# The routed feed-forward's loop over blocks: a block's result taken one step earlier, implied waits left out, the expert's digit read a block ahead

### What is the reference?

```python
logits = flat @ router_w.T                       # flat: 2048 tokens x 64
probs = softmax(logits); topk_probs, topk_idx = top_k(probs, 2)
topk_probs = topk_probs / (sum(topk_probs) + 1e-09)
h1 = einsum('nc,ehc->neh', flat, w1)             # 8 experts, 682 hidden (padded to 768)
h3 = einsum('nc,ehc->neh', flat, w3)
h = silu(h1) * h3
y = einsum('neh,ech->nec', h, w2)
out = einsum('ne,nec->nc', gates, y)
```

### What was edited?

VectorE takes the result of block b-2 in step b between the two halves, where it took that of block b-3 at the start of step b; ScalarE's multiply for it moves from the end of the step to between its halves. Waits that follow from others are left out, on TensorE three per block, on ScalarE and VectorE some more. The digit of the next block's expert is made a register value in the middle of the second hidden half, where the expression was used at the first weight of the block.

```diff
@@ -813,23 +813,27 @@
                 expert, word = {}, [0]
 
                 def transposes(b):
                     pe.wait_ge(gathered[b % 4], 16 * (b // 4 + 1))
-                    if b >= 2:
-                        pe.wait_ge(xb_rdy, b - 1)
                     dst = bank(4 + b % 2).bitcast(F16)
                     for s in range(2):
                         mm = pe.transpose(dst[:, s * P:(s + 1) * P], xg[b % 4][:, s * P:(s + 1) * P], ident[:])
                     mm.then_inc(tp_rdy, 1)
                     if b % 8 == 0:
                         word[0] = pe.value_load(word_i[:, b // 8:b // 8 + 1], min_val=0, max_val=8 ** 8 - 1)
-                    expert[b] = word[0] // 8 ** (b % 8) % 8
+                def number(b):
+                    expert[b] = pe.snap(word[0] // 8 ** (b % 8) % 8, min_val=0, max_val=7)
 
                 def hidden(b, half):
-                    if half == 0:
-                        pe.wait_ge(xb_rdy, b + 1)
                     if b:
                         pe.wait_ge(gg_rdy, 2 * b + half - 1)
+                    elif half == 0:
+                        pe.wait_ge(xb_rdy, 1)
                     for w in range(2):
+                        if half and w and b + 1 < NBLK:
+                            number(b + 1)
                         for c in range(3):
                             wt = W13[:, bass.ds(expert[b], 1), w, (3 * half + c) * P:(3 * half + c + 1) * P]
                             for i in range(2):
@@ -838,9 +842,8 @@
                     mm.then_inc(hh_rdy, 1)
 
                 def outputs(b, half):
                     pe.wait_ge(gg_lo, 2 * b + half + 1)
-                    if half == 0 and b >= 2:
-                        pe.wait_ge(ys_rdy, b - 1)
                     n, o = 2 * (b % 2) + half, bank(6 + b % 2)
                     for c in range(3):
                         wt = W2[:, bass.ds(expert[b], 1), 3 * half + c, :, :].rearrange("p a s n -> p (a s n)")
@@ -850,6 +853,7 @@
                     mm.then_inc(yy_used, 1)
 
                 transposes(0)
+                number(0)
                 for b in range(NBLK + 2):
                     if b + 1 < NBLK:
                         transposes(b + 1)
@@ -1023,8 +1027,6 @@
                 def high(b, odd, half):
 
                     act.wait_ge(gg_rdy, 2 * b + half + 1)
-                    if not (isinstance(b, int) and b < 2):
-                        act.wait_ge(yy_used, 2 * b + half - 3)
                     act.copy(fh[2 * odd + half], f32[half]).then_inc(gg_hi, 1)
 
                 def outputs(b, u4, turn):
@@ -1037,16 +1039,15 @@
 
                 def step(b, u4, turn):
                     for half in range(2):
                         act.wait_ge(hh_rdy, 2 * b + half + 1)
-                        if not (isinstance(b, int) and b == 0):
-                            act.wait_ge(gg_rdy, 2 * b + half - 1)
                         act.activation(s32[half], bank(half)[:, 0:HALF], ACT.Silu).then_inc(s_rdy, 1)
                         if half:
                             high(b, u4 % 2, 0)
                         elif not (isinstance(b, int) and b == 0):
                             high(b - 1, (u4 + 1) % 2, 1)
-                    if not (isinstance(b, int) and b < 2):
-                        outputs(b - 2, (u4 + 2) % 4, turn if u4 >= 2 else turn - 1)
+                        if half == 0 and not (isinstance(b, int) and b < 2):
+                            outputs(b - 2, (u4 + 2) % 4, turn if u4 >= 2 else turn - 1)
 
 
                 act.activation(scratch[:], scratch[:], ACT.Silu)
@@ -1475,15 +1476,13 @@
 
                 def columns(b, odd):
 
                     dve.wait_ge(tp_rdy, b + 1)
-                    if not (isinstance(b, int) and b < 2):
-                        dve.wait_ge(hh_rdy, 2 * b - 2)
                     dve.tensor_copy(xb[odd], bank(4 + odd).bitcast(F16)[:, 0:256]).then_inc(xb_rdy, 1)
 
                 def low(b, odd, half):
                     dve.wait_ge(gg_hi, 2 * b + half + 1)
-                    if not (isinstance(b, int) and b < 2):
-                        dve.wait_ge(yy_used, 2 * b + half - 3)
                     n = 2 * odd + half
                     dve.tensor_tensor(fl[n], f32[half], fh[n], ALU.subtract).then_inc(gg_lo, 1)
 
@@ -1494,8 +1493,6 @@
 
                 def step(b, u4, is_last=False):
                     odd = u4 % 2
-                    if not (isinstance(b, int) and b < 3):
-                        outputs(b - 3, (u4 + 1) % 4)
                     if not is_last:
                         columns(b + 1, 1 - odd)
                     for half in range(2):
@@ -1507,6 +1504,8 @@
                             low(b, odd, 0)
                         elif not (isinstance(b, int) and b == 0):
                             low(b - 1, 1 - odd, 1)
+                        if half == 0 and not (isinstance(b, int) and b < 2):
+                            outputs(b - 2, (u4 + 2) % 4)
 
                 columns(0, 0)
                 for b in range(4):
@@ -1517,7 +1516,7 @@
                 for b in range(NBLK // 4 * 4, NBLK):
                     step(b, b % 4, is_last=(b == NBLK - 1))
                 low(NBLK - 1, (NBLK - 1) % 2, 1)
-                for b in (NBLK - 3, NBLK - 2, NBLK - 1):
+                for b in (NBLK - 2, NBLK - 1):
                     outputs(b, b % 4)
                 for q in range(4):
                     cols = slice(4 * q, 4 * q + 4)
```

### What does the profiler show before the change?

How to read it: one execution, slowest core, us unless ns; L and a number is a source line. 1 busy time by engine, 2 the same in 40 slices (tenths; PEclk the granted TensorE clock), 3 DMA queues, 4 the chain that set the end, 5 groups by cost and what they waited for, 6 DMA issues and landing times.

```text
span 423.1 us, 13743 instructions
## 1 busy us (share of the span) xinstructions
PE 301.0 (71%) x5349; PEld 202.8 (48%) x5349; DVE 283.7 (67%) x590; ACT 218.6 (52%) x426; POOL 169.6 (40%) x128
## 2 busy tenths in 40 slices
PE   0369979989647699762857804165999999999950
PEld 0356657455434122212757703133777777777740
DVE  2873955599985535759240397952888888887853
ACT  3646627667434577535552436000767676676740
POOL 5200082267210456499200040005366666666540
PEclk9999989999955599995559976555999999999985
DMA  4105649340034799400002502001011111111004
GB/s 148 46 4 121 139 149 193 114 152 5 5 115 159 273 398 412 159 2 0 2 2 66 220 0 99 0 0 32 25 35 36 39 33 37 33 39 32 32 14 152
DMA packets 31178, 37.20 MB, mean 88 GB/s; under 512 B 20964, under 2 KB 23524, under 8 KB 29716
## 3 DMA queue, kind: packets, MB, share of 16 engines
q1 hardware_dynamic: 28628, 32.55, 23.6%
q0 software_dynamic: 2496, 3.84, 3.0%
HBM read 29.33 MB, written 7.14 MB: 86 GB/s over the span
## 4 chain that ended last, share of the span: by engine, by line
PE 35%; DVE 12%; issue 4%; ACT 2%; DMA 2%; POOL 1%; SPq 1%; DVEq 0%; POOLq 0%; ACTq 0%
PE ps L836 16%; PE ps L848 5%; PE ps L747 2%; PE ps L804 2%; PE ps L760 2%; DVE arena L1167 1%; PE ps L849 1%; DVE arena L1186 1%; PE ps L821 1%; ACT arena L1004 1%; PE ps L438 1%; PE ps L731 1%; PE ps L780 1%; PE ps L722 1%; DVE arena L1449 1%
## 5 line engine op out<-in xcount | busy, mean ns | idle before, releaser
L836 PE MATMUL ps<-arena 128*128 128x128 f16 x936 | 74.6, 226 | 5.1 <-DVE arena L1505 2.8
L1043 ACT ACTIVATE arena<-ps 128x384 f32<-128x384 f32 x78 | 38.2, 490 | 66.4 <-PE ps L836 66.4
L836 PEld LDWEIGHTS ps<-arena 128*128 x936 | 54.5, 99 | 19.5 <-issue 12.4
L1132 POOL DMA_INDIRECT arena<-rows_x,arena x39 | 38.0, 973 | 52.8 <-DVE arena L1464 40.6
L1505 DVE TENSOR_TENSOR arena<-ps,arena 128x384 f32<-128x384 f32 x78 | 43.5, 558 | 20.1 <-ACT arena L1043 15.8
L1144 POOL DMA_INDIRECT parts<-arena x39 | 38.4, 984 | 35.2 <-DVE arena L1492 32.8
L1091 POOL TENSOR_TENSOR arena<-arena 128x1024 f32<-128x1024 f32 x8 | 23.1, 2910 | 55.9 <-DMA arena<-c_dram 55.9
L1488 DVE TENSOR_TENSOR arena<-arena 128x384 f16<-128x384 f32 x78 | 42.8, 549 | 0.1
L1112 POOL TENSOR_TENSOR arena<-arena 64x768 f16<-64x768 f32 x16 | 26.3, 1641 | 39.6 <-ACT arena L972 39.6
L848 PE MATMUL ps<-arena 128*128 x234 | 38.2, 228 | 2.0 <-DVE arena L1492 1.6
L1028 ACT CAST arena<-arena 128x384 f16<-128x384 f32 x78 | 39.2, 503 | 0.0
(11 more groups left out here) (207 smaller groups left out, 623.9 us busy)
## 6 DMA issues: line engine op xcount, KB each, us to landing
arena<-in_wc SPq DMA_DIRECT2D x8, 1024.0 KB, 8.0
arena<-in_w SPq DMA_DIRECT2D x16, 384.0 KB, 5.6
c_dram<-arena SPq DMA_DIRECT2D x32, 128.0 KB, 2.8
arena<-c_dram SPq DMA_DIRECT2D x16, 256.0 KB, 4.6
arena<-in_w SPq DMA_DIRECT2D x1, 1536.0 KB, 8.6
arena<-in_numbers SPq DMA_DIRECT2D x1, 1024.0 KB, 9.6
rows_x<-arena SPq DMA_DIRECT2D x1, 1024.0 KB, 3.9
arena<-parts SPq DMA_DIRECT2D x8, 128.0 KB, 2.5
```

What stands on the lines that cost most here:

```text
L836: mm = pe.matmul(bank(2 * w + half)[:, c * P:(c + 1) * P], wt.rearrange("p a n -> p (a n)"), xb[b % 2][:, i * P:(i + 1) * P], start=(i == ...
L1043: act.activation(s32[half], bank(half)[:, 0:HALF], ACT.Silu).then_inc(s_rdy, 1)
L1132: pool.indirect_dma_start(xg[b % 4], None, rows_x, bass.IndirectOffsetOnAxis(ap=row_i[:, b:b + 1], axis=0)).then_inc(gathered[b % 4], 16)
```

### How long did it take before?

| | |
|---|---|
| time, median of 3 (lowest to highest) | 426.8 us (424.53 to 426.81) |
| profiled execution: span | 423.1 us |
| TensorE busy, of the span | 301.0 us (71%) |
| VectorE busy | 283.7 us (67%) |
| ScalarE busy | 218.6 us (52%) |
| GpSimd busy | 169.6 us (40%) |
| first hidden matmul of the loop | 293.35 us |
| last scatter starts | 411.68 us |
| TensorE busy and granted clock, 340 to 360 us | 19.40 of 20 us, 1.00 |
| VectorE, ScalarE, GpSimd busy there | 17.17, 13.98, 13.12 us |

### What was predicted before the run?

TensorE's sequencer queue, with no time over, was taken as the bound. Saving 123 ns a block over 37 blocks (4.6 us) and 1.6 us at the end: 426.8 - 4.6 - 1.6 = 420.6, stated as 421.0 us, range 417.5 to 425.0.

### What happened to the run time?

New time over old: 0.9678, so faster.

The changed kernel takes 412.31 us (median of 4 runs, 411.03 to 413.73) against 426.74 us before: a ratio of 0.9678, 95% interval [0.9633, 0.9723], that is 13.7 us less, more than twice the 5.8 us that were forecast. The profiled execution has a span of 411.5 us, where it was 423.1.

A forecast was written before the change was run, and what follows sets the result against it.

The forecast's parts named there:

- TensorE's sequencer is the bound, not data: In the loop, most of TensorE's idle time is issue, not a wait for data; its sequencer has no time over.
- Three waits of 51 ns each, 153 ns a block: Three separate wait instructions (lines 818, 831, 843) leave TensorE's queue, each saving 51 ns per block, over 37 blocks.
- The digit's operation is moved, and costs 30 ns more: The digit's operation, up to 166 ns, moves into the second half at about its old cost, plus some 30 ns.
- The last blocks give 1.6 us: At the end, the last scatter, held by block 36's landing, can start at about 410.1 us, not 411.68: 1.6 us less.
- The stall of 1.59 us on TensorE: In the last blocks of the kernel before, TensorE idles 1.59 us until VectorE has taken block 36's result.
- The result's new place does no harm, and the waits dropped on ScalarE and VectorE lie off the path: VectorE's extra 0.28 us before the second half's product leaves 0.6 us slack; dropped waits of 17 to 40 ns gain nothing.

### Why the prediction had the direction right and the size wrong

The kernel became faster by 13.7 us (ratio 0.9678, interval 0.9633 to 0.9723; 412.31 us), and 421.0 us with a range of 417.5 to 425.0 was forecast. The main cause is the three wait instructions per block that left TensorE's sequencer queue. With these three put back and everything else as changed, the kernel took 424.44 us, where the kernel before took 425.35 us beside it, and its loop 113.00 us, as before (112.69); without them the loop takes 101.47 us. That is 11.2 us of the 12.8 us that can be placed in the traces.

- "TensorE's sequencer is the bound, not data": right. Of the idle time ahead of TensorE's weight loads between 300 and 400 us, 12.2 us in 43 gaps were called issue before, and 6.7 us in 22 gaps after. TensorE's busy time stayed at 19.4 to 19.5 of 20 us at a granted clock of 1.00 while the matmuls in it went from 266 to 294. A wait instruction added on a value reached long before lengthened the loop by 3.12 us. (The 53 ns that the forecast gave for a pair of load and matmul without a register operation is 55 ns in the trace; no term of its sum hangs on it.)
- "Three waits of 51 ns each, 153 ns a block": this is the step that failed. The length of the wait's own row was taken for what it costs. Start to start it takes 105 ns of the queue, and the loop gave 11.22 us for 112 waits, 100 ns each. Two of the three taken out of the kernel before gave 111 ns each (417.61 us against 425.35); one put back into the changed kernel cost 84 ns (415.53 us); one added at a place where it waits for nothing cost 80 ns (417.25 us against 413.51). The trace of the kernel before held the hint: between the loads of the second hidden half and of the outputs the spacing was 234 ns with one wait of 51 ns in it and no other operation out of the usual, and the forecast didn't account for that gap (128 ns without the wait).
- "The digit's operation is moved, and costs 30 ns more": wrong in both. It isn't moved: a register operation of up to 166 ns still stands at the first weight of a block. With the digit as a bare expression in the old place the kernel took 412.01 us, the same. The 1.1 us that the forecast charged for it was never paid. What changed, and by the waits alone, is when it runs: with no wait standing around the transposes it starts ahead of their loads and is partly covered by them.
- "The last blocks give 1.6 us": right, to the tenth. From the last hidden matmul to the last scatter it was 5.83 us and is 4.22; with the three waits put back it was 4.21, and with two waits taken out of the kernel before it stayed 5.84. So TensorE's waits have no part in it. The forecast's path is in the traces too: the last scatter was held by the landing of block 36's, which with the result taken a step earlier is complete 0.8 us before GpSimd is free, and it now starts 0.30 us behind block 37's. The stall of 1.59 us on TensorE is gone (0.82 us on another operand is left). The waits dropped on ScalarE and VectorE weren't put back alone, so that they have no share in the 1.6 us is argued, not shown.
- "The result's new place does no harm, and the waits dropped on ScalarE and VectorE lie off the path": right. The product that the second half needs ends 0.46 us before it is needed (median 0.45, never under 0.33 us), where 0.6 us was forecast, and with TensorE's waits back the loop is 0.3 us longer than before, not shorter. Nor do they give anything with two of the three waits out of TensorE's queue: from the kernel before without two of the three waits (loop 104.35 us) to the changed one (101.47 us) it is 78 ns for each third wait, no more than such a wait costs.
- The earlier result does have an indirect share. It makes the wait for the result follow from another; with the result taken later, leaving this wait out would be a race, so that this part wasn't tried alone.

In the sum: the traces place 12.8 us where the forecast's terms gave 6.2. Of the 6.6 us between them, 5.5 are the waits (11.2 us at 100 ns each, where 5.7 us were put at 51 ns each), and 1.1 are the charge for the digit. Why a wait costs 78 ns at one place and 111 ns at others was only followed in part. A remainder of 0.9 us between the traces (12.8) and the ratio (13.7) is within the interval and isn't explained.

### What carries over to other kernels?

Where the sequencer feeds an engine with no time over, price an instruction that stands in its queue by the distance from its start to the next one's start (105 ns here), not by its own row (51 ns); what came off the loop was 78 to 111 ns each. In this program the first wait at a place rides on the instruction behind it, and one added so cost nothing; the second, on another semaphore, becomes an instruction: so order the other engines' work so that one wait implies the others. And read from the compiled program whether a value "computed earlier" really moved, before counting on it.

### What did the runs show of the hardware?

A wait instruction on TensorE's queue whose value was reached long before takes as much queue time as one on a value of the block or two before: 51 ns in its row, 105 to 106 ns to the next instruction. A single added wait cost nothing (101.48 against 101.47 us), the second at the same place 3.1 us over 39 blocks. The Trainium skill's page "Perfetto Trace Analysis", section "Identifying Dependency Chains", says that an instruction waiting on several engines may have EventSemaphore instructions put in front of it for the further conditions; the kernel with the two added waits shows just that, one such instruction of 51 ns per block (37 of them between 300 and 400 us), and the kernel with one added wait shows none.

TensorE's sequencer runs ahead of the recorded loads: a register operation of 157 ns began 43 ns before the loads that precede it in the program (344.454 and 344.497 us; the median is 43 ns as well), so part of a long one is covered where no wait stands near.
